# First block opened by halves of 256 tokens, and the passes of two products taken turn by turn

### What does this kernel compute?

```python
h = rotate(x, q_left=cond_256, q_right, spectral_gate)   # a linear map of the channels, lane by lane
probs = softmax(h @ Wr.T)                                # 8 experts
y = gelu(h @ W1[7] + b1[7]) @ W2[7] + b2[7]              # expert 7 alone, 256 -> 1024 -> 256
out = x + y * probs[:, 7:8]                              # x is 2 x 1024 x 256, float32
```

### What does the change do?

The small operands come in one transfer, already in columns, and W1 and W2 are laid out on the host by the piece that a transfer takes; the first piece of W1 leads the queue. The first piece of W1 is folded with the R before its normalisation (`R_raw`), and VectorE multiplies the norms in as it splits the result. The first block's x is turned and split by halves of 256 tokens, and the first products of tiles 0 and 1 are taken together by those halves (`opening`); the other three folds follow. From then on a tile's six first passes and the eight second passes of the tile two before it are issued alternately (`both_products`), except for tiles 0 and 1 of a block and the first block's tile 2.

```diff
-    WARM_UP = 5
+    NE = (small.shape[1] - KC * N_QUAT - 16 - FT) // KC
+    WARM_UP = 7
...
-            sp.dma_start(quats[:, :], quat_rows).then_inc(q_loaded, 16)
+            sp.dma_start(w1_raw[:, :, chunk(0)], W1_first).then_inc(w1_loaded[0], 16)
             for i in range(2):
                 tiles = slice(i * TT // 2, (i + 1) * TT // 2)
                 sp.dma_start(x_in[:, tiles, :], x_blocks[0, :, tiles, :]).then_inc(first_x_loaded[i], 16)
-            w1_rows = W1[E7].rearrange("(p k) f -> p k f", p=P)
-            for i in range(N_CHUNKS):
-                sp.dma_start(w1_raw[:, :, chunk(i)], w1_rows[:, :, chunk(i)]).then_inc(w1_loaded[i], 16)
-            w2_tiles = W2[E7].rearrange("(t p) c -> p t c", p=P)
+            sp.dma_start(w1_raw[:, :, CHUNK:], W1_rest).then_inc(w1_loaded[1], 16)
             for i in range(FT // W2_TILES):
                 tiles = slice(i * W2_TILES, (i + 1) * W2_TILES)
-                sp.dma_start(w2[:, tiles, :], w2_tiles[:, tiles, :]).then_inc(w2_loaded[i], 16)
+                sp.dma_start(w2[:, tiles, :], W2[i]).then_inc(w2_loaded[i], 16)
...
                 s = f % SLOTS
                 nc.scalar.activation(h_hi[:, s, :], pre[f % 2][:, :], ACT.Gelu,
                                      bias=b1_cols[:, f:f + 1]).then_inc(h_hi_ready, 1)
+                if b == 0 and f == 0:
+                    split_w1(1)
                 nc.scalar.activation(h_all[:, s, :], pre[f % 2][:, :], ACT.Gelu,
                                      bias=b1_cols[:, f:f + 1]).then_inc(h_ready, 1)
-            for k in range(KC):
-                split_x(0, k)
-            split_w1(0)
-            split_w1(1)
+            for half in range(2):
+                split_first_x(half)
             split_router()
-            act.wait_ge(small_copied, 2)
             for b in range(N_BLOCKS):
                 for f in range(FT):
                     gelu(b, f)
-                    if b == 0 and f < 2:
-                        split_w1(2 + f)
+                    if b == 0 and f == 0:
+                        split_w1(2)
+                        split_w1(3)
                     if f == 4 and b < LAST:
                         for k in range(KC):
                             split_x(b + 1, k)
...
+            dve.wait_ge(step, 9)
+            nc.vector.tensor_tensor(R_raw[:, :, :], lane_eye[:, :].unsqueeze(1).to_broadcast([P, KC * 4, SQ]),
+                                    gated[:, :, :].rearrange("p k c -> p (k c)").unsqueeze(2)
+                                    .to_broadcast([P, KC * 4, SQ]), ALU.mult).then_inc(R_raw_ready, 1)
             dve.wait_ge(inv_norms_ready, 1)
             nc.vector.tensor_tensor(inv_both[:, :], inv_norms[:, 0, :], inv_norms[:, 1, :],
                                     ALU.mult).then_inc(step, 1)
+            dve.wait_ge(R_raw_ready, 1)
             dve.wait_ge(step, 10)
-            nc.vector.tensor_tensor(scaled[:, :].rearrange("p (k c) -> p k c", k=KC), gated[:, :, :],
-                                    inv_both[:, :].unsqueeze(2).to_broadcast([P, KC, 4]),
-                                    ALU.mult).then_inc(step, 1)
-            dve.wait_ge(step, 11)
-            nc.vector.tensor_tensor(R[:, :, :], lane_eye[:, :].unsqueeze(1).to_broadcast([P, KC * 4, SQ]),
-                                    scaled[:, :].unsqueeze(2).to_broadcast([P, KC * 4, SQ]),
-                                    ALU.mult).then_inc(R_ready, 1)
-            dve.wait_ge(small_transposed, 1)
-            nc.vector.tensor_copy(wr_cols[:, :, :], wrT_ps).then_inc(small_copied, 1)
-            nc.vector.tensor_copy(b1_cols[:, :], b1_ps).then_inc(small_copied, 1)
+            for k in range(KC):
+                mine = slice(4 * k, 4 * k + 4)
+                nc.vector.tensor_scalar(R[:, mine, :], R_raw[:, mine, :], inv_both[:, k:k + 1], None,
+                                        ALU.mult).then_inc(R_ready, 1)
...
+            def first_w1_high(k):
+                dve.wait_ge(folded, k + 1)
+                nc.vector.tensor_scalar(w1_hi[:, k, chunk(0)], first_fold_banks[k], inv_both[:, k:k + 1], None,
+                                        ALU.mult).then_inc(w1_first_hi_ready, 1)
+            def first_w1_low(k):
+                dve.wait_ge(w1_first_hi_ready, k + 1)
+                nc.vector.scalar_tensor_tensor(
+                    out=w1_lo[:, k, chunk(0)], in0=first_fold_banks[k], scalar=inv_both[:, k:k + 1],
+                    in1=w1_hi[:, k, chunk(0)].bitcast(F32), op0=ALU.mult,
+                    op1=ALU.subtract).then_inc(w1_first_lo_ready, 1)
...
                         op0=ALU.mult, op1=ALU.add).then_inc(y_ready, 1)
             for k in range(KC):
-                split_x(0, k)
-            split_w1(0)
-            split_w1(1)
+                first_w1_high(k)
+            for k in range(KC):
+                first_w1_low(k)
+            for half in range(2):
+                split_first_x(half)
             split_router()
             split_w2(0)
+            split_w1(1)
             for b in range(N_BLOCKS):
                 if b > 0:
                     finish(b - 1)
                 low_hidden(b, 0)
                 if b == 0:
                     split_w1(2)
+                    split_w1(3)
+                    low_hidden(b, 1)
                     split_w2(1)
-                    low_hidden(b, 1)
-                    split_w1(3)
                     logits_of(b)
                 else:
                     logits_of(b)
...
-            pe.wait_ge(ident_ready, 1)
+            pe.wait_ge(warm_zeroed, 1)
             for _ in range(WARM_UP):
-                nc.tensor.matmul(lT_bank[:, 0:P], ident[:, :], ident[:, :], start=True, stop=True)
...
+                nc.tensor.matmul(lT_bank[:, 0:P], warm[:, :], warm[:, :], start=True, stop=True)
+            def fold(i):
+                pe.wait_ge(w1_loaded[min(i, 1)], 16)
+                if i == 2:
+                    pe.wait_ge(wr_lo_ready, 1)
+                elif i == 3:
+                    pe.wait_ge(xT_lo_ready, 2)
...
+            def opening():
+                def products(w, part_of_x, half, f, ends=False):
+                    tokens = slice(half * HALF, (half + 1) * HALF)
+                    for k in range(KC):
+                        last = nc.tensor.matmul(pre[f][:, tokens], w[:, k, f * P:(f + 1) * P], part_of_x[0][:, k, tokens],
+                                                start=(w is w1_hi and part_of_x is xT_hi and half == 0 and k == 0),
+                                                stop=(ends and k == KC - 1), skip_group_check=True)
+                    return last
+                pe.wait_ge(w1_first_hi_ready, KC)
+                for half in range(2):
+                    pe.wait_ge(xT_hi_ready, half + 1)
+                    for f in range(2):
+                        products(w1_hi, xT_hi, half, f)
+                    if half == 0:
+                        pe.wait_ge(w1_first_lo_ready, KC)
+                    for f in range(2):
+                        products(w1_lo, xT_hi, half, f)
+                for f in range(2):
+                    for half in range(2):
+                        pe.wait_ge(xT_lo_ready, half + 1)
+                        last = products(w1_hi, xT_lo, half, f, ends=True)
+                    last.then_inc(pre_done, 1)
+            def ready_for_first(b, f):
+                if b == 0 and f % 2 == 0:
+                    pe.wait_ge(w1_lo_ready, f // 2)
+                pe.wait_ge(h_ready, FT * b + f - 1)
+            def first_pass(b, f, w, part_of_x, k, start=False, stop=False):
+                return nc.tensor.matmul(pre[f % 2][:, :], w[:, k, f * P:(f + 1) * P], part_of_x[b % 2][:, k, :],
+                                        start=start, stop=stop)
             def first_product(b, f):
-                if b == 0 and f == 1:
-                    pe.wait_ge(wr_lo_ready, 1)
-                elif b == 0 and f % 2 == 0:
-                    pe.wait_ge(w1_lo_ready, f // 2 + 1)
-                if not (b == 0 and f < 2):
-                    pe.wait_ge(h_ready, FT * b + f - 1)
-                bank = pre[f % 2]
-                cols = slice(f * P, (f + 1) * P)
-                hi, lo = xT_hi[b % 2], xT_lo[b % 2]
-                steps = [(w1_hi, hi, 0), (w1_hi, lo, 0), (w1_hi, hi, 1), (w1_hi, lo, 1), (w1_lo, hi, 0), (w1_lo, hi, 1)]
-                for n, (w, part_of_x, k) in enumerate(steps):
-                    last = nc.tensor.matmul(bank[:, :], w[:, k, cols], part_of_x[:, k, :],
-                                            start=(n == 0), stop=(n == len(steps) - 1))
-                last.then_inc(pre_done, 1)
+                ready_for_first(b, f)
+                first_pass(b, f, w1_hi, xT_hi, 0, start=True)
+                first_pass(b, f, w1_hi, xT_lo, 0)
+                first_pass(b, f, w1_hi, xT_hi, 1)
+                first_pass(b, f, w1_hi, xT_lo, 1)
+                first_pass(b, f, w1_lo, xT_hi, 0)
```

(183 more changed lines are left out.)

### What does the profiler show before the change?

The page is one execution under the profiler, slowest core; times in us unless marked ns, Lnnn a source line. Parts: engine busy times, 40 slices in busy tenths (PEclk is TensorE's granted clock), DMA queues, the critical chain, the costliest instruction groups (busy, mean ns, idle before and its releaser), DMA issues.

```text
span 105.8 us, 1452 instructions
## 1 busy us (share of the span) xinstructions
PE 101.2 (96%) x537; PEld 87.2 (82%) x537; DVE 67.8 (64%) x156; ACT 48.5 (46%) x79; POOL 27.2 (26%) x18
## 2 busy tenths in 40 slices
PE   4999999999999999999999999999999999999980
PEld 4998888888888888888888888888888899999970
DVE  1764999899520999698222999697215995276251
ACT  4066862484431484584414454764404544444400
POOL 3300005970000006970000009940000019920000
PEclk9999999999999999999999999999999999999999
DMA  2989970026330022071600040000500040000005
GB/s 44 309 243 305 249 102 10 0 51 147 74 127 0 0 119 85 0 175 23 198 3 0 0 198 0 6 0 0 198 0 0 0 198 0 6 0 0 0 2 196
DMA packets 10550, 8.12 MB, mean 77 GB/s; under 512 B 6824, under 2 KB 9520, under 8 KB 10544
## 3 DMA queue, kind: packets, MB, share of 16 engines
q1 hardware_dynamic: 10240, 7.76, 25.7%
q10 hardware_dynamic: 304, 0.27, 0.8%
HBM read 5.94 MB, written 2.10 MB: 76 GB/s over the span
## 4 chain that ended last, share of the span: by engine, by line
PE 95%; DVE 1%; POOL 0%; issue 0%; DVEq 0%; POOLq 0%
PE pre L577 41%; PE acc L584 21%; PE acc L590 14%; PE lT_bank L541 3%; PE acc L587 3%; PE acc L586 3%; PE lT_bank L501 2%; PE acc L520 2%; PE acc L513 1%; DVE y L450 1%; PE extra L520 1%; PE lT_bank L520 1%; PE pre L556 0%; PE pre L553 0%; PE pre L559 0%
## 5 line engine op out<-in xcount | busy, mean ns | idle before, releaser
L298 ACT ACTIVATE h_hi<-pre,b_cols 128x512 fp32r<-128x512 f32 x32 | 22.1, 690 | 46.2 <-PE pre L577 45.2
L403 DVE TENSOR_TENSOR h_lo<-h_all,h_hi 128x512 fp32r<-128x512 f32 x32 | 21.9, 691 | 15.3 <-ACT h_all L300 15.2
L584 PE MATMUL acc<-w_parts,h_hi 128*128 128x512 f32 x96 | 26.9, 391 | 0.0
L577 PE MATMUL pre<-xT_hi,w_hi 128*128 128x512 f32 x62 | 24.7, 398 | 0.0
L577 PE MATMUL pre<-xT_lo,w_hi 128*128 128x512 f32 x62 | 24.5, 395 | 0.0
L259 POOL TENSOR_TENSOR exps<-e_const,shifted 128x32 f32<-128x32 f32 x4 | 22.7, 5677 | 0.3
L590 PE MATMUL acc<-w_parts,h_lo 128*128 128x256 f32 x128 | 22.5, 283 | 0.0
L300 ACT ACTIVATE h_all<-pre,b_cols 128x512 f32<-128x512 f32 x32 | 21.8, 681 | 0.0
L590 PEld LDWEIGHTS acc<-w_parts,h_lo 128*128 128x128 f32 x128 | 19.6, 189 | 2.1 <-DVE h_lo L403 0.4
L584 PEld LDWEIGHTS acc<-w_parts,h_hi 128*128 128x128 f32 x96 | 17.8, 188 | 3.7
L577 PE MATMUL pre<-xT_hi,w_lo 128*128 128x512 f32 x62 | 19.2, 391 | 0.0
(11 more groups left out here) (76 smaller groups left out, 72.4 us busy)
## 6 DMA issues: line engine op xcount, KB each, us to landing
x_sq<-in_x SPq DMA_DIRECT2D x12, 128.0 KB, 3.0
x_in<-in_x SPq DMA_DIRECT2D x3, 512.0 KB, 3.3
out<-y SPq DMA_DIRECT2D x3, 512.0 KB, 2.6
w_raw<-in_W SPq DMA_DIRECT2D x4, 256.0 KB, 4.5
w<-in_W SPq DMA_DIRECT2D x4, 256.0 KB, 6.0
x_in<-in_x SPq DMA_DIRECT2D x2, 256.0 KB, 3.1
out<-y SPq DMA_DIRECT2D x2, 128.0 KB, 1.9
out<-y ACTq DMA_DIRECT2D x2, 128.0 KB, 1.9
```

The source lines that it names most:

```text
L298: nc.scalar.activation(h_hi[:, s, :], pre[f % 2][:, :], ACT.Gelu, bias=b1_cols[:, f:f + 1]).then_inc(h_hi_ready, 1)
L403: nc.vector.tensor_tensor(h_lo[:, s, :], h_all[:, s, :], h_hi[:, s, :].bitcast(F32), ALU.subtract).then_inc(h_lo_ready, 1)
L577: last = nc.tensor.matmul(bank[:, :], w[:, k, cols], part_of_x[:, k, :], start=(n == 0), stop=(n == len(steps) - 1))
L584: nc.tensor.matmul(acc[j][:, :], rows, w2_parts[:, f, :, :], start=(f == 0), stop=False)
```

### How long did it take before?

| | before |
|---|---|
| median of 2 runs | 109.92 us (109.35 to 110.5) |
| the profiled execution: its time, and its span | 107.63 us, 105.8 us |
| TensorE busy | 101.2 us, 96% |
| VectorE busy | 67.8 us, 64% |
| ScalarE busy | 48.5 us, 46% |
| granted TensorE clock, 40 slices | 9 (90% or more of full speed) in all |
| chain that ended last | TensorE 95% of the span |

### What happened to the run time?

Slower: a run takes 9.0% more time than it did.

The changed kernel takes 119.54 us (median of 11 runs, 117.42 to 121.18) against 109.92 us (10 runs, 108.08 to 112.0): slower, ratio 1.0902, 95% interval 1.0818 to 1.0986. Every ratio here is taken from fast runs alone, those near the shortest run of their kernel, so that it differs a little from the quotient of two medians. The profiled execution took 119.08 us, with a span of 117.3 us.

The account below looks back on a forecast made before the run. The prediction took TensorE to bound the kernel and added 6.6 us for three boundaries and 0.3 for the end to 109.9, with zero for the opening: 116.8 us. It stated 116.7 us, range 114.8 to 118.3.

Parts of the forecast that it names:

- TensorE is the bound, and a wait in its queue moves the end: Whole kernel: waits run along TensorE almost without a gap, so only a wait in its queue or less work moves the end.
- Each of three boundaries costs 2.2 us more, 6.6 in all: Tile 2 of later blocks: TensorE stands from 36.26 to 38.70, 2.4 us for 0.2, so 2.2 more each, 6.6 in all.
- 2.2 more at each of three boundaries, 6.6 in all: Block boundaries: the sum's only term for them, 6.6 us, with nothing catching up since TensorE is the bound.
- The end costs 0.3 us: After the last pre-activations: TensorE has too little work left while the low part is made; about 0.3 us lost.
- its own terms, 2.0 us less 1.8: At the end: low part made 2.0 us after the pre-activations; low passes (0.36 us) and one second product (1.44) between.
- The first block has no cost from the turns: First block: the sum held no term for turns there, only the opening's zero and later boundaries and end.
- The opening is worth zero, give or take 0.6 us: Kernel start to tile 3 of the first block: the new opening gains little, zero, give or take 0.6 us.
- The way to no slowdown, that turns between banks make passes shorter: 23 tiles with turns: 0.2 us off each, 4.7 us; with the opening's best, 111.5 us; chance of within 2%: 0.07.

### Why was the prediction right in its direction and wrong in its size?

The kernel became slower because TensorE, which bounds it, was made to wait at the head of tile 2 of each later block for the low hidden part of tile 0 (`h_lo`), before any of the 14 passes taken in turns there; and because its clock fell after two of these three stops in the profiled execution and, by the mean clocks, after one to three of them in the others. With that one wait moved down to just ahead of the low passes, all else as changed, the kernel took 109.43 us instead of 119.54 (1.0112 of the kernel before instead of 1.0902).

- *TensorE is the bound, and a wait in its queue moves the end.* Right: the chain lay on TensorE, and the blocks grew by the stops.
- *Each of three boundaries costs 2.2 us more, 6.6 in all, because VectorE makes the low part only behind eight operations of the block before.* Right, and slightly small: 2.33, 2.32 and 2.32 us where the clock stayed up, 6.97 in all. The first is from the changed kernel. The second is from a run in which nine passes into a bank that nothing reads were added in each stop, which held the clock at 1.000; the third is taken to be like the second.
- *"2.2 more at each of three boundaries, 6.6 in all", as the whole price of the boundaries.* This step failed: it counted the standing alone and priced all work behind a stop at the rate of before. In the profiled execution TensorE's granted clock fell to 1.2 GHz behind the second and third stop; those blocks took 1.57 and 1.61 us longer than with the stops filled by added passes, 3.2 us in all. With TensorE kept busy through the stops, the kernel took 116.35 us at clock 1.000; standing still, 119.54 us. That 116.35 comes so close to the predicted 116.7 is in part luck, as the terms below were off in both directions. In twelve executions of the changed kernel (the eleven timed runs and one more, of which one was traced) the mean granted clock was near 0.985, 0.970 or 0.956, and those with one value had spans near 116, 117.5 and 119 us: the steps of about 1.5 us fit one, two or three falls. The Trainium skill, "TensorE: Matmul & The Clock Gate", section "HAM oscillation — how this bites in real kernels", reckons half of the throttled time as lost. The trace agrees: slow passes stand from 66.59 to 70.00, and half of that stretch, 1.7 us, is near the 1.57 measured.
- *The end costs 0.3 us.* Too small, and its own terms, 2.0 us less 1.8, give 0.2: the last tile's weights stood waiting 0.56 us for the low part, and with the stops filled the piece from the last router to the last results is 2.87 us longer than before, that is 0.55 besides the stop.
- *The first block has no cost from the turns.* No term of the sum stood for it, and it cost 0.51 us: the same wait at the head of later tiles of that block, all but gone (0.04 us) once it stood ahead of the low passes.
- *The opening is worth zero, give or take 0.6 us.* Off by a little more than its bounds. In the traces the first router came 0.46 us later; timed, the new opening and layout without the turns gave 0.9923 of the time before (0.9876 to 0.997), about 0.8 us gained. How that goes with the later router isn't settled. The sum also added terms read from an execution of 107.63 us to a median of 109.92.
- *The way to no slowdown, that turns between banks make passes shorter,* did not come: a tile's 14 passes still take 2.77 us in the turns (42.71 to 45.48 in the changed kernel, 2.76 before).

So the traced 11.67 us are 0.46 in the opening, 0.51 in the first block, 6.97 in three stops, 3.18 in two falls of the clock and 0.55 at the end. The medians are only 9.62 us apart, mainly because the traced execution of the kernel before, at 107.63 us, was 2.29 us shorter than its median.

### What carries over to other kernels?

When passes of two products are taken turn by turn, put each wait ahead of the first pass that needs it, not at the head of the group: here the wait at the head held back nine passes that did not need the low part. When a change makes TensorE stand still, price two things: the stop itself, and the stretch at half clock that may follow it. If the stop can't be removed, work that needs nothing from the late operand fills it, and even useless passes there gained some 3 us.

### What did the runs show of the hardware?

- Stops of the same 2.1 us did not always bring the clock down: in the profiled execution the first had no fall behind it, the second and third had one each. The fall came some 1.4 us after work had begun again (65.19 to 66.59) and some 1.5 us behind the third stop (granted clock 1.00 from 92.26 to 93.74, 0.50 from there to 97.10), not at once. Why a given stop has one isn't settled here.
- The four fold matmuls of the first piece of W1 took 1.01 us in the old kernel and 2.05 with the turns alone, which share one opening; they took 1.36 in the changed kernel, 1.85 without its turns and 1.95 with its stops filled, which share the other. The granted clock was 1.00 each time. No run here tells why.
- The old kernel's 13 runs spread over 107.91 to 112.38 us, and the 10 with the new opening and layout but no turns over 107.13 to 108.33; the mean granted clock was 0.995 to 1.000 in both, so the clock does not tell them apart. The cause isn't settled here, and the layout was not tried apart from the opening.
